# Second expert layer in plain fp32 with streamed weights and an output scatter

### Which function is being tuned?

```python
def _L1_attn_ref(x, ...):                       # causal linear attention, then a feed-forward
    ...
    V = heads(h @ Wv + bv)
    attn = causal_linear_attention(Q, K, V)
    x = x + (attn @ Wo + bo)
    h2 = layer_norm(x, ln2_g, ln2_b)
    ffn = jax.nn.relu(h2 @ W1 + b1) @ W2 + b2
    return x + ffn

def _L1_ffn_ref(x, gate_w, w1, w2, w3, sw1, sw2):
    wts, idx = jax.lax.top_k(xf @ gate_w.T, 1)   # the softmax of one value is 1
    ...
    h = silu(einsum('nd,eid->nei', xf, w1)) * einsum('nd,eid->nei', xf, w3)
    y = einsum('nei,edi->nd', h * comb[:, :, None], w2)
    return y + gelu(xf @ sw1.T) @ sw2.T

h = h + _L1_attn_ref(_layernorm(h), ...)
h = h + _L1_ffn_ref(_layernorm(h), ...)
```

### What does the change do?

- The bias rows of attention are broadcast to 128 partitions and added on VectorE; before, each was a matmul of a row of ones. The parts of the second half are interleaved with those of the first, and two sets of filler products (`keep_clock`) are gone.
- The shared expert and the routed experts use plain fp32 matmuls, without the split into high and low parts. In the tiles the weights are the stationary operand of the first products, so the hidden values come out transposed already.
- The first weights (512 KB a tile) are streamed by SyncE's queue into eight slots at an address from a register, four of them before the rows are scattered; the second weights of all experts (2 MB) are loaded once, and TensorE addresses them through a register.
- The ranks are counted in fp16, and the router works by halves.
- GpSimd also scatters H, with the shared expert's result in it, into the tiles' slots; the sum is formed there, and each tile's rows are scattered to the output itself. Ten filler products stand ahead of the tile loop.

```diff
 # GpSimd
-            for t in range(MT):
-                if t + 2 < MT:
-                    first_weights(t + 2)
-                if t >= 2:
-                    second_weights(t)
-                if t >= 4:
-                    results(t - 4)
...
+            for T in range(NT):
+                pool.wait_ge(s["shared_added"], T // 4 + 1)
+                pool.indirect_dma_start(h_grouped, bass.IndirectOffsetOnAxis(ap=place_i[:, T:T + 1], axis=0),
+                                        H[:, T, :], None).then_inc(s["h_scattered"], 16)
+            for t in range(MT):
+                pool.wait_ge(s["y_added"], out_step(t))
+                pool.indirect_dma_start(rows, bass.IndirectOffsetOnAxis(ap=yrow_i[:, t:t + 1], axis=0), hs[:, t, :],
+                                        None, bounds_check=ROWS - 1, oob_is_err=False).then_inc(s["out_stored"], 16)
 # SyncE
+            sp.wait_ge(s["norm_ready"], 4)
+            sp.dma_start(w2_all.rearrange("p (e n) -> p e n", e=E1), a["expert2"].rearrange("(e p) n -> p e n", p=P)
+                         ).then_inc(s["w2_loaded"], 16)
+            expert_weights(range(0, W13_FIRST))
             sp.wait_ge(s["rows_scattered"], 16 * NT)
+            for k, part in enumerate(XG_PARTS):
+                slots_loaded(xg, x_grouped, part, f"xg_loaded{k}")
+            expert_weights(range(W13_FIRST, W13))
+            sp.wait_ge(s["h_scattered"], 16 * NT)
+            for k, part in enumerate(HS_PARTS):
+                slots_loaded(hs, h_grouped, part, f"hs_loaded{k}")
+            expert_weights(range(W13, W13 + W13_FIRST))
+            expert_weights(range(W13 + W13_FIRST, MT))
-            for h in range(2):
-                sp.dma_start(Y[:, 4 * h:4 * h + 4, :], y_rows[4 * h * P:(4 * h + 4) * P, :].rearrange(
-                    "(t p) d -> p t d", p=P)).then_inc(s[f"y_loaded{h}"], 16)
...
 # TensorE: attention's end
-            keep_clock(2, 2)
-            attention_transposed(1, 0)
-            back_projected(1, 1)
...
-            hidden1(0, 6)
+            inner_transposed(0, 6)
+            attention_transposed(1, 0)
+            hidden1(0, range(0, 1))
+            back_projected(1, 1)
+            hidden1(0, range(1, FF // P))
             output1(0, 7)
-            hidden1(1, 0)
+            inner_transposed(1, 0)
+            hidden1(1, range(FF // P))
...
-            keep_clock(2, 5)
+            logits1(0)
+            shared1_in(0, range(0, 2))
             pe.wait_ge(s["norm_ready"], 8)
             transposed(lambda T: XN[:, T, :], 1, 1)
+            logits1(1)
+            shared1_in(0, range(2, C1))
+            ranks()
+            shared1_out(0)
+            shared1_in(1, range(C1))
+            shared1_out(1)
+            keep_clock(2, 10)
 # TensorE: the tiles
+            def tile_in(t):
+                pe.wait_ge(s["xt_ready"], t + 1)
+                pe.wait_ge(w13_loaded[t % W13], 16 * (t // W13 + 1))
+                for j in range(2):
+                    wait(pe, ("silu_ready", "hs_ready")[j], t - 1)
+                    for c in range(C1):
+                        mm = pe.matmul(bank[2 + 2 * (t % 2) + j][:, P * c:P * c + P],
+                                       w13[t % W13][:, I1 * j + P * c:I1 * j + P * c + P],
+                                       hT[t % 2][:], start=True, stop=True)
+                    mm.then_inc(s[("s1_done", "s3_done")[j]], 1)
+
+            def tile_out(t, expert):
+                pe.wait_ge(s["hs_ready"], t + 1)
...
+                for c in range(C1):
+                    mm = pe.matmul(bank[t % 2][:, 0:D], hid[t % 2][:, P * c:P * c + P],
+                                   w2_all[:, bass.ds(expert + P * c, P)], start=(c == 0), stop=(c == C1 - 1))
+                mm.then_inc(s["yg_done"], 1)
...
+            for t in range(MT + 1):
+                if t < MT:
+                    if t % GROUP == 0:
+                        experts += nc.values_load_multi_w_load_instructions(
+                            tab_2[0:1, t:min(t + GROUP, MT)], engines=[pe.engine], ...)[1]
+                    tile_in(t)
+                    if t + 1 < MT:
+                        tile_transposed(t + 1)
+                if t > 0:
+                    tile_out(t - 1, experts[t - 1])
 # VectorE: the sum of a tile (the first six in one step)
+                if t == COPIED:
...
+                    dve.tensor_tensor(hs[:, 0:COPIED, :], hs[:, 0:COPIED, :], ys, ALU.add).then_inc(s["y_added"], 1)
+                if t > COPIED:
...
+                    dve.tensor_tensor(hs[:, t - 1, :], hs[:, t - 1, :], bank[(t - 1) % 2][:, 0:D], ALU.add
+                                      ).then_inc(s["y_added"], 1)
```

More of the change, by code:

```diff
@@ L47 @@
 MT = (ROWS - E1) // P + E1
+XG_PARTS = (range(0, 2), range(2, 8), range(8, MT))
+COPIED = 6
+W13 = 8
+W13_FIRST = 4
+HS_PARTS = (range(0, COPIED), range(COPIED, MT))
 EPS = 1e-5
@@ L139, in audio_tower @@
         tab_e = sb("tab_e", [1, NW], I32)
+        tab_1 = sb("tab_1", [1, MT], I32)
+        tab_2 = sb("tab_2", [1, MT], I32)
         pk = sb("pk", [P, NT, K0])
@@ L163, in audio_tower @@
         X1 = over[:, 12 * ROWS:13 * ROWS].rearrange("p (t d) -> p t d", d=D)
+        w2_all = over[:, 4 * ROWS:8 * ROWS]
+        xg = over[:, 8 * ROWS:8 * ROWS + MT * (D + 1)].rearrange("p (t d) -> p t d", d=D + 1)
+        hs = over[:, 0:MT * D].rearrange("p (t d) -> p t d", d=D)
+        ys = over[:, 12 * ROWS:12 * ROWS + COPIED * D].rearrange("p (t d) -> p t d", d=D)
         reps_at = [ring_at + SLAB * 4]
@@ L188, in audio_tower @@
         assert erq_at[0] <= place_at[0]
+        w3_at = [place_at[0]]
         z1 = [sb(f"z1{u}", [P, NHEAD, S]) for u in range(2)]
@@ L192, in audio_tower @@
         vecT = [sb(f"vecT{u}", [P, NC, 2, S]) for u in range(2)]
+        w13 = [sb(f"w13{u}", [P, 2 * I1], at=w3_at) for u in range(W13 // 2)]
+        assert w3_at[0] <= place_at[0]
         assert slab_at[0] + SLAB * 4 + (WAHEAD - 1) * GROUP * FEW * 4 <= place_at[0]
@@ L202, in audio_tower @@
         xr = sb("xr", [P, AHEAD, RW], at=[place_at[0]])
[L203 to L206, removed]
+        w13 += [sb(f"w13{u}", [P, 2 * I1]) for u in range(W13 // 2, W13)]
         lo_hot = sb("lo_hot", [P, NT, P, K0], F16, at=lowbits_at)
@@ L210, in audio_tower @@
         sw = sb("sw", [P, IS_CHUNKS, FEW], at=shared_at)
[L211 to L217, removed]
+        headones_r = sb("headones_r", [P, P], F32R, at=[place_at[0]])
+        wring.append(sb("wring_last", [P, GROUP, FEW]))
         act_s = [sb(f"act_s{u}", [P, 512]) for u in range(2)]
@@ L220, in audio_tower @@
         rows_at = [place_at[0]]
-        hidh = [sb(f"hidh{u}", [P, 512], F32R) for u in range(2)]
-        hidl = [sb(f"hidl{u}", [P, 512], F32R) for u in range(2)]
+        ksqh = [sb(f"ksqh{u}", [P, 512], F32R) for u in range(2)]
+        ksql = [sb(f"ksql{u}", [P, 512], F32R) for u in range(2)]
         yr = [[sb(f"yr{u}{j}", [P, D], at=rows_at) for j in range(LATER)] for u in range(BACK)]
         assert rows_at[0] <= place_at[0]
[L225 to L231, removed]
+        hi_tok = sb("hi_tok", [P, NT, PT, K0], F16)
         lg = vt[0][:].rearrange("p (t e) -> p t e", e=E0)
@@ L354, in audio_tower @@
         rows_back = [sem(f"rows_back{u}") for u in range(BACK)]
+        w13_loaded = [sem(f"w13_loaded{u}") for u in range(W13)]
         w_loaded = [sem(f"w_loaded{r}") for r in range(WAHEAD)]
@@ L416, in windows, with part_of, out_step @@
                 skip_runtime_bounds_check_because="sums of counts that add up to PAIRS, and at most E0 - 1")[1]
[L418 to L435, removed]
+        def part_of(t):
+            return next(k for k, part in enumerate(XG_PARTS) if t in part)
+        def out_step(t):
+            return 1 if t < COPIED else t - COPIED + 2
         ROOTS = [0, 1] + [0, 0, 1, 1] + [0, 1] + [0, 1] + [0, 1]
@@ new lines, in _, with expert_weights @@
+            sp.dma_start(w2_all.rearrange("p (e n) -> p e n", e=E1), a["expert2"].rearrange("(e p) n -> p e n", p=P)
+                         ).then_inc(s["w2_loaded"], 16)
+            def expert_weights(tiles):
+                experts = nc.values_load_multi_w_load_instructions(
+                    tab_1[0:1, tiles.start:tiles.stop], engines=[sp.engine], min_val=0, max_val=E1 - 1,
+                    skip_runtime_bounds_check_because="a count of experts, at most E1 - 1")[1]
+                for t, expert in zip(tiles, experts):
+                    wait(sp, "s3_done", t - W13 + 1)
+                    sp.dma_start(w13[t % W13][:], a["expert13"].rearrange("(e p) n -> e p n", p=P)[
+                        bass.ds(expert, 1), :, :].rearrange("e p n -> (e p) n")).then_inc(w13_loaded[t % W13], 16)
@@ new lines, in slots_loaded @@
+            def slots_loaded(dst, src, part, signal):
+                sp.dma_start(dst[:, part.start:part.stop, :], src[P * part.start:P * part.stop, :].rearrange(
+                    "(t p) d -> p t d", p=P)).then_inc(s[signal], 16)
+            sp.wait_ge(s["places_ready"], 2)
```

(219 more changed lines are left out.)

295 lines of the change are left out of this document (37 added, 258 removed).

### Where does the old version spend its time?

One profiled execution on the slowest core, in us unless ns is written; L12 is line 12 of the kernel. 1 busy time (PEld: TensorE's weight loads), 2 busy tenths in 40 slices (PEclk: granted clock), 3 DMA queues, 4 the chain that ended last, 5 costly groups with the idle time before them and its releaser, 6 DMA issues. The chain is left out here.

```text
span 623.0 us, 10205 instructions
## 1 busy us (share of the span) xinstructions
PE 489.2 (79%) x3325; PEld 337.6 (54%) x3325; DVE 395.1 (63%) x851; ACT 220.1 (35%) x469; POOL 221.3 (36%) x227
## 2 busy tenths in 40 slices
PE   5666677779997776878777997687999897698982
PEld 1111111257776444767666997544566465476872
DVE  6688888778999675566564444238644346587871
ACT  0000000068785262344343544312100343566760
POOL 0000000110311104777776677722630001647762
PEclk9999999999999885798898999999996896879995
DMA  8999999530000013986675798351000000456742
GB/s 349 414 416 422 422 422 422 161 106 3 1 1 2 18 52 87 328 269 213 208 235 188 237 304 284 120 219 69 1 1 1 0 1 8 134 176 209 217 147 67
DMA packets 46839, 108.01 MB, mean 173 GB/s; under 512 B 8282, under 2 KB 34014, under 8 KB 41909
## 3 DMA queue, kind: packets, MB, share of 16 engines
q1 hardware_dynamic: 35862, 79.71, 34.9%
q0 software_dynamic: 9216, 25.45, 12.9%
q10 hardware_dynamic: 1718, 2.32, 1.1%
HBM read 100.63 MB, written 8.27 MB: 175 GB/s over the span
## 5 line engine op out<-in xcount | busy, mean ns | idle before, releaser
L1017 DVE TENSOR_TENSOR ring<-ring 128x2048 f32<-128x2048 f32 (+2 forms) x41 | 91.6, 2239 | 23.7 <-DMA ring<-in_tok_main 23.7
L1528 PE MATMUL bank<-ring 128*64 128x512 f32 (+1 forms) x320 | 78.8, 615 | 30.9 <-DVE ring L1017 30.9
L829 POOL TENSOR_TENSOR rstd<-var_eps,neg_half 128x4 f32<-128x4 f32 (+1 forms) x12 | 13.9, 1159 | 224.3 <-DVE var_eps L979 201.9
L875 POOL DMA_INDIRECT xr<-xn_rows,tok_i x64 | 61.8, 966 | 43.1 <-DVE tok_i L1360 23.9
L883 POOL DMA_INDIRECT pair_rows<-yr,row_i x64 | 62.5, 976 | 25.9 <-issue 14.6
L1528 PEld LDWEIGHTS bank<-ring 128*64 128x64 f32 (+1 forms) x320 | 20.2, 138 | 90.3 <-DVE ring L1017 63.1
L1251 DVE TENSOR_TENSOR hid<-bank,act_s 128x512 f32<-128x512 f32 x38 | 26.2, 691 | 47.2 <-ACT act_s L635 30.6
L1753 PE MATMUL bank<-ring,wring 128*128 x384 | 50.0, 285 | 1.7 <-issue 0.9
L1753 PEld LDWEIGHTS bank<-ring,wring 128*128 128x128 f32 x384 | 47.4, 200 | 4.2 <-issue 4.0
L680 ACT COPY YT<-bank 128x128 f32 x128 | 34.1, 267 | 41.5 <-PE bank L1764 29.5
L541 ACT COPY H<-bank 128x512 f32<-128x512 f32 x2 | 1.1, 588 | 106.3 <-PE bank L1528 106.3
(11 more groups left out here) (306 smaller groups left out, 1103.3 us busy)
## 6 DMA issues: line engine op xcount, KB each, us to landing
ring<-in_tok_main SPq DMA_DIRECT2D x38, 1120.0 KB, 11.8
wring<-in_few SPq DMA_DIRECT2D x96, 192.0 KB
wring_last<-in_few SPq DMA_DIRECT2D x32, 192.0 KB
ring<-pair_rows SPq DMA_DIRECT2D x8, 512.0 KB, 6.5
xr<-xn_rows,tok_i POOLq DMA_INDIRECT x64, 3.7
pair_rows<-yr,row_i POOLq DMA_INDIRECT x64
x_grouped<-in_empty_rows ACTq DMA_DIRECT2D x1, 967.5 KB, 5.6
ring<-x_grouped SPq DMA_DIRECT2D x15, 64.5 KB
```

Of the source, the lines that this page charges most:

```text
L875: pool.indirect_dma_start(xr[:, i % AHEAD, :], None, xn_rows, bass.IndirectOffsetOnAxis(ap=tok_i[:, i:i + 1], axis=0)).then_inc(rows_fetch ...
L1017: dve.tensor_tensor(w, w, m, ALU.mult).then_inc(s["tok_masked"], 1)
L1528: return pe.matmul(bank[h][S * b2:S * b2 + S, :], src[:, B * D:B * D + S], src[:, 1024 * b2 + 512 * h:1024 * b2 + 512 * h + 512], **flags)
```

### How long did it take before?

| | before |
|---|---|
| median of 3 runs | 622.65 us (620.68 to 624.95) |
| profiled execution, its own time | 624.84 us |
| span of its trace | 623.0 us |
| mean granted TensorE clock | 0.914 |
| busy: TensorE / VectorE / ScalarE / GpSimd | 489.2 / 395.1 / 220.1 / 221.3 us |
| TensorE busy in 580 to 600 us | 17.85 of 20 us |
| GpSimd busy in 580 to 600 us | 15.20 of 20 us |
| DMA in 580 to 600 us | 211 GB/s |
| bias products of attention (L1885), 6 records | 4.3 us |
| weight gathers (L919), 30 | 30.3 us |
| result scatters (L926), 15 | 17.6 us |

### What happened to the run time?

New time over old: 0.9457, so faster.

The kernel after takes 587.8 us, the median of four runs (585.8 to 590.3), against 623.8 us for the kernel before; the ratio is 0.9457 with a 95% interval of 0.941 to 0.950. The traced execution has a span of 587.2 us, 35.8 us less than the 623.0 of before, and a mean granted clock of 0.93. Some executions of one and the same kernel are slower at a lower granted clock; every ratio in this document is formed without them, while a median takes in all four executions of its kernel.

A forecast was written before the change was run, and what follows sets the result against it. TensorE was taken to bind the tile loop. Normalised rows 5 us earlier, places near 513, first product near 533, a 49 us loop ending near 584, plus 6 us, gave 590 us; range 577 to 604.

The forecast's parts named there:

- the chain of waits in the old loop: Old tile loop: waits run on GpSimd, two weight gathers per tile at 1.0 us each, a result scatter at about 1.0, gaps.
- The new loop: Loop over 15 tiles: TensorE binds it, 3.3 us a tile, 49 us in all, where the old loop took about 66.
- The end: After the loop: last tile's hidden values, output products and one scatter that writes the output itself, 6 us.
- From the normalised rows to the places: Route from normalised rows to token places, 15 us before: 8 us less, with places ready near 513 us.
- To the first product: Places to the loop's first product: scattering x, reloading tiles and the filler put it near 533 us, weights already there.
- Attention's end: Last attention stage: biases on VectorE, interleaved second half and dropped fillers bring the normalised rows 5 us earlier.
- The way to slower: Tile loop: all at granted clock 0.55, its 49 us become 89 and the time 631 us; chance of slower 0.03.

### Why was the prediction right, and where its terms were not?

The forecast was 590 us, 5% faster; the kernel takes 587.8. The main cause of the gain is the loop over the 15 tiles of routed tokens: from its first product to the end of its last it took 65.6 us and takes 42.9, which is 22.7 of the 35.8 us between the two traces.

- **Why the old loop was slow.** The forecast said that the chain of waits in the old loop ran on GpSimd, with two weight gathers and a result scatter a tile. That is right and not all. With the gathers moved to SyncE's queue the loop took 56.9 us; with the gathers kept and the low parts of the split left out (one product for three) it took 55.9, at 3.85 us a tile, all of it GpSimd issuing two gathers and a scatter. With both edits it took 45.7 us and the kernel 599.9. So the weight gathers and the split arithmetic carry about half each, and the two add. The remaining 2.8 us, from 45.7 to 42.9, were not taken apart; in the loop with both edits TensorE still waited for the rows of the tiles, ScalarE was nearly full, and the granted clock was 0.74. The Trainium skill's page "DMA: Bandwidth & Descriptors", section "SWDGE vs HWDGE vs iDMA", says that a processor of GpSimd computes the descriptors of what GpSimd issues, while SyncE's come from hardware. The traces fit that: an indirect DMA holds GpSimd for about 1.0 us, and SyncE issues four 512 KB loads in 1.9 us.
- **The new loop is TensorE's**, as forecast: busy for all of 15 us in its middle at the full clock. Its size was off: the forecast took 0.26 us for a plain fp32 product of 128 columns, from the first expert layer's busy time, and 3.3 us a tile. In the loop eight of them take 1.79 us, 0.224 each, and a tile 2.79 us; from the first product to the last tile's hidden products it took 40.8 us (533.5 to 574.4) where 49 were forecast, 8 too long. The forecast also slipped in its sum: 533 and 49 make 582, and it went on from 584.
- **The end** was the step that failed. The forecast gave 6 us from the last tile's hidden products to the finish, and it took 12.8 (574.4 to 587.2). It had counted on a short finish because the rows no longer go through a buffer and are not loaded back. The last rows do land at 579.9 us, 3.1 us after the last sum at 576.8; but the program ends when GpSimd's drain, an instruction at the end of its program, has ended, at 587.0 us. Before, that drain (10.4 us) ran while the rows were loaded back, summed and stored, and ended 1.2 us after them. With plain stores on SyncE's queue in place of the scatters of the output the kernel ended 2.0 us after the last sum instead of 10.4 and took 579.7 us. So the change took away work that lay almost whole under the drain: from the last product to the end the two kernels need 11.5 and 10.8 us.
- **From the normalised rows to the places** 15.3 us became 8.4, where the forecast had 8 us less. Three other traces of the old code, with other tile loops, took 13.8 to 13.9 us there, so some 5.5 of the 6.9 us fit the change: this term too was forecast too large.
- **To the first product** the forecast said 533 us, and it came at 533.5, but for another reason. The forecast had scatter, reload and filler in this stretch; in the trace it is TensorE alone, with the shared expert and the fillers, and the rows wait for it. Without the fillers the product came 4.5 us earlier after the places, the first tile ran 1.2 us slower, and the kernel took 584.0 us. That the number was met is luck in part: the trace of after was 3.9 us later than that of before at the end of the first expert layer, which the change does not touch.
- **Attention's end** was forecast to gain 5 us. The traces show 8.6 from the end of the first expert layer to the normalised rows (104.4 and 95.8 us). Three runs of the old attention code with other tile loops took 100.1, 99.6 and 99.6 us there, and two more of the new code 97.4 and 95.1; the trace of before had a granted clock of 0.50 in 475 to 485 us, the three others 0.86, 0.83 and 0.83. So about 4 us fit the change, and the rest the clock in that one trace. No run put the attention part back alone: this term is argued, not shown.
- **The way to slower** (a loop at half the clock, 631 us by the forecast, though 590 and 40 make 630) did not come about: the clock was 1.00 in the loop.

So the loop, forecast to end at 584 us and ended at 574.4, and the end, forecast 7 us too short, nearly cancelled; the time was met more closely than its terms, and that closeness is luck.

### What carries over to other kernels?

When one engine is the pace of a loop, look at how busy the next ones are before promising its whole gain: here GpSimd's floor of 3.85 us a tile and the split arithmetic, which kept VectorE and TensorE over 90% busy in the middle of the loop as soon as the gathers were moved, each gave less than half of the gain, and only with both gone did the loop fall to 45.7 us. An indirect store by GpSimd as the last act of a program can cost more than its landing: here the rows landed 2.2 us after the last scatter began, and the drain ended 9.2 us after it. Plain stores took that off the end. Weigh a filler ahead of a wait against what it saves: here 8.6 us of fillers put the first product 4.5 us later and saved 1.4 us of the loop (42.9 against 44.3 us).

### What did the runs show of the hardware that was not expected?

GpSimd's drain ends 8.6 to 10.2 us after its last indirect DMA starts, in all seven traces: 612.6 to 622.8 before, 577.7 to 587.0 after, 527.5 to 536.2 with plain stores, although in the kernel after the rows had landed 7 us earlier. Why it lasts so long no run shows. In the old loop with its gathers moved to SyncE's queue, with and without the low parts, it ended at 604.4 and 596.1 us, 0.3 to 0.4 us before the last store had landed, so there the store set the end.

Splitting an fp32 product into three fp32r products is no saving at 128 columns. Three such products in the old loop (timeline of the kernel before: start us, length us; the weight loads show the steps):

```profile
607.38 0.19 PEld L2011 LDWEIGHTS bank<-hidh,hidh 128*128 128x128 f32 x1
...
607.49 0.19 PEld L2012 LDWEIGHTS bank<-hidl,hidh 128*128 128x128 f32 x1
...
607.60 0.19 PEld L2013 LDWEIGHTS bank<-hidh,hidl 128*128 128x128 f32 x1
...
607.72 0.19 PEld L2011 LDWEIGHTS bank<-hidh,hidh 128*128 128x128 f32 x1
```

From one group of three to the next 0.34 us pass, where a plain fp32 product of the new loop takes 0.224, both at a granted clock of 1.00, and without any work for ScalarE and VectorE. At 512 columns it is the other way round for TensorE: an fp32r product of the old shared expert took 0.23 to 0.24 us (at 514 us in the trace of before, clock 1.00), so three take about 0.7, and a plain fp32 product, as in the ten fillers (8.59 us), 0.86.

TensorE's granted clock was lower in the old loop without its low parts: 0.61 between 560 and 575 us, with 47 products there, against 0.97 in the kernel before in the same stretch, with 76. GpSimd set the pace of that loop at 3.85 us a tile all the same.
